# A two-layer graph kernel: its first stage rebuilt around the adjacency stream

## The chip, the cores and the metric

One core of a Trainium2 chip runs the kernel. The metric is the device time of one execution in microseconds. The cores' engines are TensorE (PE in the profile, PEld for its weight loads), VectorE (DVE), ScalarE (ACT), GpSimd (POOL) and SyncE (SP). Each has its own queue of instructions in order; SP, ACT and POOL also issue DMAs. Engines wait for each other by semaphores.

## The reference, cut to what matters

x is 4096 x 512 fp32, adj is 4096 x 4096 int32 (0 or 1, symmetric, with ones on the diagonal in these inputs). Both layers normalise their input first and add it back.

```
# layer 0: attention, 8 heads of 64
h = relu(layernorm(x)); g = (h @ W.T) by heads
e[i,j,hd] = leaky_relu(e_src[i,hd] + e_dst[j,hd], 0.2)
alpha = softmax over j, where adj + eye > 0
x = x + (sum_j alpha[i,j,hd] * g[j,hd])
# layer 1: mean over neighbours
h = relu(layernorm(x)); mask = adj > 0; deg = row sums of mask
agg = mask @ h / max(deg, 1)
x = x + relu(concat(h @ W_self + b_self, agg @ W_nb + b_nb) @ W_comb + b_comb)
```

## The kernel before, in words

There are 32 tiles of 128 rows (NT). The exponential of a leaky sum is split by its sign into two products, so that a head's attention is a masked sum of values that were scaled beforehand by exp of e_dst (bp for one sign, bm for the other). Each scaled value is kept as two fp16 numbers, a high and a low part, with a 65th column for the denominator. The masks are bytes.

The kernel is a row of blocks, each with a barrier at its end; in a block every engine has its own list.

**First block (lines 160 to 381).** SP loads W, x and the diagonal blocks of adj, then adj in 32 quarters of 2 MB (L173), two buffers. VectorE makes the statistics of all 32 tiles (L215, L218) and then, per quarter, casts adj to a bf16 mask (L259), halves it three times to count degrees (L268, L271) and copies the products of one tile out of PSUM (L277, L278). TensorE, per quarter: 32 transposes of the mask (L364), 4 transposes of the normalised tile (L370), the product with W (L376: an fp32 product of 128x512 is two instructions per 128 rows, so 8 per tile) and the scores with Wa (L378, 16 columns, 8 per tile). ScalarE normalises the tile (L318), copies its transpose (L321) and turns the transposed mask into bytes (L326), which go to DRAM as maskT in rows of 512 bytes. The self loop is put in by a separate path: the diagonal blocks are loaded, cast, transposed and written over maskT by GpSimd (L445), and their raw values are kept for layer 1 (diag_raw).

**Second block (from L420).** The maximum of e_dst (L490), its reduction across partitions on GpSimd (L451), the exponentials, and then per head the values of all tiles: val on VectorE (L512), the high part on ScalarE (L566), the low part on VectorE (L520), the store by SP (L439). Beside it TensorE multiplies W_self and W_nb with the halves of W_comb (L467 transposes, L472 the bias, L477 the products), so that layer 1 needs one product for each.

**Heads (from L604).** 4 blocks of 1024 rows times 8 heads, each with 8 groups of 4 tiles. ScalarE and VectorE make the step function of the sum's sign (L687, L723), VectorE ands and xors it with the mask (L739, L745), TensorE multiplies (L808, L810: 64 instructions a group, 130 columns). The masks of a block are loaded from maskT into mt, two blocks' worth.

**Layer 1, products (from L860).** Per tile: residual and statistics on VectorE (L899, L903), normalising on ScalarE (L989), transposes on TensorE (L1036), 24 product instructions of 512 columns into two PSUM banks, which alternate by tile between 2 and 3, and 4 and 5 (L1048). VectorE takes the self part out (L935, it raises self_ready), ScalarE the high part of the neighbour part (L1001), VectorE its low part (L938, it raises gl_ready). TensorE's products wait on both semaphores, which begin at 2:

```
    def products(t, k):                       # lines 1040 to 1043, before
        pe.wait_ge(hT_ready, t + 3)
        pe.wait_ge(self_ready, t + 1)
        pe.wait_ge(gl_ready, t + 1)
```

SP stores the self part from sf when self_ready has passed the tile.

**Last block (from L1075).** mask times h of layer 1, 64 instructions of 512 columns a tile (L1102); the masks come from maskT, their diagonal from diag_raw.

## Time and profile before

| what | us |
|---|---|
| median of 3 runs (2027.9 to 2035.44) | 2034.38 |
| the profiled execution, its own time | 2029.44 |
| its span, first to last instruction | 2027.4 |
| PE busy in the span | 1856.5 |
| DVE busy | 1359.2 |
| ACT busy | 1174.1 |

Two lines of the page give the shape, in 40 slices of 50.7 us; a digit is the busy share in tenths, DMA the mean of 16 DMA engines:

```profile
PE   2788985489999999999999999995999999999999
DMA  9799974783323523344332333337432333333310
```

The first eight slices are the two blocks before the heads: DMA is full in most of them, and PE is not. From the ninth on PE is full but for one slice, where layer 1 begins. A wait in the trace stands in brackets as idle time with the work that ended it.

### The profile page before, as it was taken

The page shows a single profiled execution, that of the slowest core. Times are in us where ns is not written, and L with a number is a line of the kernel's source. Part 1 is how long each engine was busy: PE and PEld are TensorE (multiplying, and loading weights), DVE is VectorE, ACT ScalarE, POOL GpSimd, SP SyncE. Part 2 cuts the span into 40 slices and gives each one's busy share as a digit, 9 for nine tenths or more (in the row PEclk, how much of TensorE's full clock was granted, in tenths as well). Part 3 has the DMA queues.
Part 4 walks back from the last instruction along what each step waited for, and adds up shares of the span by engine and source line. Part 5 has one row for each costly group of instructions (what it writes and reads, how often), then busy time and mean ns, then how long its engine had stood idle before and what let it go on. Part 6 is the DMA issues. An engine that isn't in the chain of part 4 may idle for free. (4 is left out here: it accounts for less than half of the span.)

```text
span 2027.4 us, 49365 instructions
## 1 busy us (share of the span) xinstructions
PE 1856.5 (92%) x21320; PEld 1424.0 (70%) x21320; DVE 1359.2 (67%) x1598; ACT 1174.1 (58%) x1378; POOL 24.8 (1%) x50
## 2 busy tenths in 40 slices
PE   2788985489999999999999999995999999999999
PEld 2566652289999999999999999982444444444444
DVE  5787777989999999999999999976653011011011
ACT  0566663498999999999999999963454000000000
POOL 0000001000000000000000000000000000000000
PEclk9999997789999999999999999997999999999999
DMA  9799974783323523344332333337432333333310
GB/s 311 277 354 340 351 252 175 279 291 101 103 87 107 188 86 109 102 143 131 107 105 85 108 104 102 94 120 235 166 130 89 126 105 96 98 105 96 98 63 21
DMA packets 190605, 306.07 MB, mean 151 GB/s; under 512 B 14368, under 2 KB 100640, under 8 KB 189536
## 3 DMA queue, kind: packets, MB, share of 16 engines
q1 hardware_dynamic: 141968, 253.91, 38.1%
q10 hardware_dynamic: 43552, 33.56, 5.0%
q0 software_dynamic: 5040, 18.09, 2.7%
q8 instruction: 15, 0.25, 0.0%
q14 instruction: 30, 0.25, 0.0%
HBM read 236.72 MB, written 68.81 MB: 151 GB/s over the span
## 5 line engine op out<-in xcount | busy, mean ns | idle before, releaser
L808 PE MATMUL PS<-vt,mp 128*128 128x130 f16 x8192 | 947.7, 218 | 19.0 <-DVE mm L745 18.2
L810 PE MATMUL PS<-vt,mm 128*128 128x130 f16 x8192 | 947.8, 221 | 0.0
L687 ACT ACTIVATE stp<-srow,bias_j 128x1024 fp8e4<-128x1024 f32 x768 | 806.6, 1150 | 82.5 <-DVE o_sb L777 73.2
L808 PEld LDWEIGHTS PS<-vt,mp 128*128 128x128 fp8e4 x8192 | 803.3, 98 | 22.2 <-issue 22.2
L810 PEld LDWEIGHTS PS<-vt,mm 128*128 128x128 fp8e4 x8192 | 781.9, 95 | 0.0
L739 DVE TENSOR_TENSOR mp<-stp,region 128x1024 int32<-128x1024 int32 x256 | 313.1, 1223 | 55.7 <-ACT stp L687 27.0
L745 DVE TENSOR_TENSOR mm<-mp,region 128x1024 int32<-128x1024 int32 x256 | 312.1, 1219 | 0.0
L1116 DVE SCALAR_TENSOR_TENSOR fin<-PS,rdeg,xs 128x512 f32<-128x512 f32 x32 | 24.0, 751 | 400.7 <-PE PS L1102 400.7
L1102 PE MATMUL PS<-gh,m1a 128*128 128x512 f16 x512 | 195.1, 381 | 3.8 <-DVEq L1109 3.8
L723 DVE TENSOR_SCALAR stp<-srow,negd_j 128x1024 uint8<-128x1024 f32 x256 | 191.4, 748 | 6.9 <-DMA srow<-s_rows_dram 6.9
L1102 PE MATMUL PS<-gl,m1a 128*128 128x512 f16 x512 | 195.1, 381 | 0.0
L1102 PE MATMUL PS<-gh,region 128*128 128x512 f16 x512 | 194.0, 379 | 0.0
L1102 PE MATMUL PS<-gl,region 128*128 128x512 f16 x512 | 194.0, 379 | 0.0
L1048 PE MATMUL PS<-fused,h1T 128*128 128x512 f16 x768 | 174.2, 384 | 0.0
L376 PE MATMUL PS<-WT,h0T 128*128 128x512 f32 x256 | 117.7, 602 | 24.2 <-ACT h0T L321 24.2
L1048 PEld LDWEIGHTS PS<-fused,h1T 128*128 128x128 f16 x768 | 74.7, 99 | 86.1 <-issue 4.7
L326 ACT ACTIVATE stage<-PS 128x1024 uint8<-128x1024 bf16 x128 | 120.6, 1036 | 2.7 <-DMA maskT_dram<-stage 2.7
L376 PEld LDWEIGHTS PS<-WT,h0T 128*128 128x128 f32 x256 | 46.0, 189 | 77.0 <-issue 69.6
L1102 PEld LDWEIGHTS PS<-gh,m1a 128*128 128x128 fp8e4 x512 | 50.3, 98 | 65.2 <-issue 5.4
L1102 PEld LDWEIGHTS PS<-gl,m1a 128*128 128x128 fp8e4 x512 | 50.3, 98 | 60.9 <-issue 1.1
L1102 PEld LDWEIGHTS PS<-gl,region 128*128 128x128 fp8e4 x512 | 50.1, 98 | 60.4
L1102 PEld LDWEIGHTS PS<-gh,region 128*128 128x128 fp8e4 x512 | 50.1, 98 | 60.4
(126 smaller groups left out, 1250.8 us busy)
## 6 DMA issues: line engine op xcount, KB each, us to landing
vt<-vals_dram SPq DMA_DIRECT2D x256, 264.0 KB, 2.7
adj_in<-in_adj_dram SPq DMA_DIRECT2D x32, 2048.0 KB, 10.1
vals_dram<-parts SPq DMA_DIRECT2D x8, 2112.0 KB, 6.9
region<-in_x_dram SPq DMA_DIRECT2D x8, 2048.0 KB, 11.0
maskT_dram<-stage ACTq DMA_DIRECT2D x32, 512.0 KB, 7.9
srow<-s_rows_dram SPq DMA_DIRECT2D x32, 512.0 KB, 4.5
region<-maskT_dram SPq DMA_DIRECT2D x16, 1024.0 KB, 9.5
xs<-x_self_dram POOLq DMA_DIRECT2D x32, 512.0 KB, 3.9
```

Source lines behind the costliest of these rows:

```text
L326: nc.scalar.activation(stage[:, q % 2, 2 * c:2 * c + 2, :], bank16(c, BF16).rearrange("p (t i) -> p t i", t=2), ACT.Copy, scale=ONE8).then ...
L376: nc.tensor.matmul(PS[:, B_H, :], h0T[:, q % 2, k, :], WT[:, k, :], start=k == 0, stop=k == FC - 1)
L687: last = nc.scalar.activation(stp[:, n % SRING, j, :].bitcast(FP8), srow[:, r % 2, :], ACT.Relu, bias=bias_j[:, h, t:t + 1], scale=BIG, sa ...
L723: nc.vector.tensor_scalar(stp[:, n % SRING, GA, :], srow[:, r % 2, :], negd_j[:, h, t:t + 1], ONE8, ALU.is_gt, ALU.mult).then_inc(dve_step ...
L739: nc.vector.tensor_tensor(words(mp[:, n % RING]), words(stp[:, n % SRING]), words(mt[:, b % 2, g * GJ:(g + 1) * GJ, :]), ALU.bitwise_and). ...
L745: nc.vector.tensor_tensor(words(mm[:, n % RING]), words(mp[:, n % RING]), words(mt[:, b % 2, g * GJ:(g + 1) * GJ, :]), ALU.bitwise_xor).th ...
L808: nc.tensor.matmul(PS[:, k, 0:VP], mp[:, g % RING, j, ks].bitcast(FP8), vt[:, t, 0:VP], start=first, stop=not first, skip_group_check=True)
L810: last = nc.tensor.matmul(PS[:, k, VS:VS + VP], mm[:, g % RING, j, ks].bitcast(FP8), vt[:, t, VS:VS + VP], start=False, stop=True, skip_gr ...
L1048: last = nc.tensor.matmul(PS[:, bank + k % 2, :], h1T[:, k % 2, hp * FC + c, :], w_parts[:, i * FC + c, wp, :], start=c == 0 and hp == wp, ...
L1102: ins = nc.tensor.matmul(PS[:, ti, :], m1_[:, j, ti * P:(ti + 1) * P].bitcast(FP8), g_[:, j, :], start=j == 0 and g_ is gh, stop=j == NT - ...
L1116: nc.vector.scalar_tensor_tensor(out=fin[:, ti % 2], in0=PS[:, ti, :], scalar=rdeg[:, bass.ds(t, 1)], in1=xs[:, ti, 1, :], op0=ALU.mult, o ...
```

## The change

Everything before the heads becomes one block.

- SP loads W, then x (its first 9 tiles into the place of the fused weights, the others into XTb), then adj in 64 halves of 1 MB, one tile of rows by 2048 columns, with three buffers; each waits for the cast three before it. After half 17 it stores the source scores (s_rows). The order of tiles begins in the middle (ORDER), so that the first four sets of 4 tiles are those of the later row blocks; they go to maskT, the last four stay in SBUF (mt), where the heads read them, and are stored after the first head's values are loaded.
- VectorE makes statistics in four batches of 8 tiles; ScalarE's root(b) stands in its list ahead of tiles 0, 5 and 10.
- TensorE transposes x tiles and makes the scores alone, first; from tile 15 on one mask tile comes after every fourth x tile. Then maximum, reduction and exponentials, with mask tiles 5 to 7 beside; then 24 periods of one mask tile and one or two tiles' products, values, high and low parts. The product with W is multiplied by bp and bm straight out of PSUM.
- Values of a pair of tiles (all heads) are stored by GpSimd's queue, 16 stores of 1088 bytes runs; GpSimd also loads the weights to be fused. The fusing comes in 18 steps beside the last six tiles' values.
- Denominators (den) are made once for all tiles. Each value row has 136 columns a sign instead of 132; the first behind the values holds 1.0. In the first head of each row block TensorE multiplies 131 columns instead of 130, and VectorE adds the two degree columns. The halving of the masks is gone.
- The diagonal is taken into the mask by one maximum with the identity on the cast tile (in every mask, layer 1's too). 4096 single elements of adj say where there was no self loop (no_loop); layer 1 subtracts them: from the degree, and, by a second VectorE operation per tile, from the self part. The copies of diagonal blocks are gone.
- In the heads VectorE reads the mask as two pieces of 128 words a row of tiles.

The core of the diff:

```diff
+                    def load_half(n):
+                        if n == 2:
+                            sp.wait_ge(w_ps, 2)
+                        if n >= 3:
+                            sp.wait_ge(cast_done, n - 2)
+                        u = slot(n)
+                        sp.dma_start(adj_in[:, n % 3], adj[u * P:(u + 1) * P, n % 2 * HALF:(n % 2 + 1) * HALF]).then_inc(adj_ld[n % 3], 16)
...
+                    for n in range(2 * MD + 2):
+                        load_half(n)
+                    sp.wait_ge(sT_ready, 1)
...
+                    for n in range(2 * MD + 2, 2 * NT):
+                        load_half(n)
...
+                    for q in range(NT // 2):
+                        pool.wait_ge(lo_ready, 4 * (q + 1))
+                        pool.wait_ge(hi_ready, 6 * (q + 1))
+                        pool.dma_start(vals[:, :, 2 * q:2 * q + 2, :].rearrange("h p t v -> p h t v"), parts[:, q % 2]).then_inc(vals_out[q % 2], 16)
...
+                    def value(t, s):
+
+                        dve.wait_ge(h_ps, t + 1)
...
+                        nc.vector.tensor_tensor(val[:, t % 2, s].rearrange("p (h d) -> p h d", h=H),
+                                                PS[:, B_H + t % 2, :].rearrange("p (h d) -> p h d", h=H),
+                                                (bp, bm)[s][:, :, t:t + 1].to_broadcast([P, H, D]), ALU.mult).then_inc(val_ready, 1)
...
+                    for m in range(NT - MD):
+                        n = 2 * (MD + m + 1)
+                        if n < 2 * NT:
+                            cast(n)
+                        for t in range(4 * m // 3, 4 * (m + 1) // 3):
+                            value(t, 0)
+                            value(t, 1)
+                            if t >= 1:
+                                rest(t - 1, 0)
+                                rest(t - 1, 1)
+                            if t >= FUSE0:
+                                for f in range(3 * (t - FUSE0), 3 * (t - FUSE0) + 3):
+                                    if f % NF > FC:
+                                        weight_rest(f)
+                        if n < 2 * NT:
+                            cast(n + 1)
+                    rest(NT - 1, 0)
+                    rest(NT - 1, 1)
...
+                    for t in range(NT):
+                        if t in (0, 5, 10):
+                            root(t // 5 + 1)
+                        transposed(t)
+                        if t + 2 < NT:
+                            normalise(t + 2)
+                        if t >= NT - 4 * MA + 3 and t % 4 == 3:
+                            stage((t - (NT - 4 * MA + 3)) // 4)
...
+                    def mask_tile(u):
+                        for n in (2 * u, 2 * u + 1):
+                            pe.wait_ge(mask_ready, n + 1)
...
+                    for m in range(NT - MD):
+                        mask_tile(MD + m)
+                        for t in range(4 * m // 3, 4 * (m + 1) // 3):
+                            product(t)
+                            if t >= FUSE0:
+                                for n in range(3 * (t - FUSE0), 3 * (t - FUSE0) + 3):
+                                    fuse(n)
...
                         nc.vector.scalar_tensor_tensor(out=sf[:, k % 2], in0=PS[:, 2 + k % 2, :], scalar=UNSCALE, in1=bias_row,
                                                        op0=ALU.mult, op1=ALU.add).then_inc(self_ready, 1)
+                        dve.wait_ge(self_ready, 2 * t + 3)
                         dve.wait_ge(gh_ready, t + 1)
+                        nc.vector.scalar_tensor_tensor(out=sf[:, k % 2], in0=PS[:, 4 + k % 2, :], scalar=own[:, bass.ds(t, 1)],
+                                                       in1=sf[:, k % 2], op0=ALU.mult, op1=ALU.add).then_inc(self_ready, 1)
...
-                        pe.wait_ge(self_ready, t + 1)
+                        pe.wait_ge(self_ready, 2 * t + 2)
```

MA is 5, MD is 8, FUSE0 is 26, NF is 9, FC is 4. self_ready still begins at 2. Four short operations on deg, rdeg and own now stand at the head of VectorE's list in the layer 1 block.

## Rows read from the trace of the kernel before

**Rows 1.** Windows: PE, PEld, DVE, ACT, POOL, granted clock, DMA share, GB/s.

```profile
0.00:47.00 47.00, 10.98 (x55) 10.91 (x56) 27.94 (x79) 2.33 (x3) 1.55 (x11) 1.00 0.98 334
...
60.00:303.70 243.70, 217.07 (x1664) 148.48 (x1664) 187.48 (x222) 161.88 (x191) 0.00 (x0) 1.00 0.95 325
...
303.70:401.00 97.30, 47.54 (x121) 24.10 (x120) 86.30 (x69) 41.28 (x26) 5.18 (x6) 0.75 0.58 224
...
414.20:1363.60 949.40, 948.56 (x16384) 946.15 (x16384) 880.38 (x919) 865.99 (x1017) 0.00 (x0) 1.00 0.37 117
...
1384.80:1579.20 194.40, 183.49 (x1009) 89.45 (x1008) 103.83 (x209) 90.23 (x127) 0.00 (x0) 0.98 0.42 142
```

**Rows 2.** Instructions in order of time, 14 to 45 us; start us, length us.

```profile
14.44 3.67 PE L339 MATMUL PS<-identf,Wl 128*128 128x128 f32 x16 [14.44 <-POOL identh L185]
...
17.91 6.84 PE L344 MATMUL PS<-a_blk,Wl 128*128 128x16 f32 x32
...
20.47 19.08 DVE L215 BATCH_NORM_STATS2 stats<-region 128x6 f32<-128x512 f32 x32
...
43.83 1.22 DVE L244 TENSOR_SCALAR fused<-fused 128x2048 bf16<-128x2048 int32 x1
```

**Rows 3.** Instructions in order of time, one quarter of the adjacency (and the first).

```profile
61.42 3.57 PE L364 MATMUL PS<-identb,mask 128*128 128x128 bf16 x32 [11.52 <-DVE mask L259]
...
77.95 1.95 PE L364 MATMUL PS<-identb,mask 128*128 128x128 bf16 x32
...
79.74 0.61 PE L370 MATMUL PS<-identf,h 128*128 128x128 f32 x4
...
80.88 3.77 ACT L326 ACTIVATE stage<-PS 128x1024 uint8<-128x1024 bf16 x4
...
81.12 3.67 PE L376 MATMUL PS<-WT,h0T 128*128 128x512 f32 x8 [0.78 <-ACT h0T L321]
...
84.63 0.96 PE L378 MATMUL PS<-Wa,h0T 128*128 128x16 f32 x8
```

**Rows 4.** Instructions in order of time, 307 to 396 us, the values.

```profile
307.26 1.74 POOL L445 DMA_DIRECT2D maskT_dram<-fused  x1 [251.52 <-POOLq L160]
...
307.29 0.36 DVE L491 TENSOR_SCALAR bias_j<-d_s 128x256 f32<-128x256 f32 x1
...
307.57 1.52 DVE L492 TENSOR_SCALAR negd_j<-d_s 128x256 f32<-128x256 f32 x1
...
318.29 0.40 POOL L451 PARTITION_ALL_REDUCE dall<-dmax  x1 [7.24 <-issue]
...
329.76 2.32 DVE L520 SCALAR_TENSOR_TENSOR parts<-parts,val 128x2080 f16<-128x2080 f16 x1
...
345.44 3.83 ACT L566 ACTIVATE parts<-val 128x2080 f16<-128x2080 f32 x2 [7.29 <-DMA vals_dram<-parts]
...
382.15 13.90 PE L477 MATMUL PS<-Wc,WpT 128*128 128x512 f32 x32
```

**Rows 5.** Busy time by stretch, around TensorE's last work before the heads.

```profile
395.00:400.00 5.00, 1.05 (x3) 0.19 (x1) 4.55 (x3) 2.37 (x2) 0.00 (x0) 0.93 1.02 433
```

**Rows 6.** Instructions in order of time, into the heads.

```profile
401.17 0.32 SPq L639 DMA_DIRECT2D srow<-s_rows_dram  x1
...
414.20 0.27 PE L808 MATMUL PS<-vt,mp 128*128 128x130 f16 x1 [18.15 <-DVE mm L745]
```

**Rows 7.** Instructions in order of time, one tile of the layer 1 products.

```profile
1503.03 5.34 PE L1048 MATMUL PS<-fused,h1T 128*128 128x512 f16 x24
...
1508.41 0.69 DVE L935 SCALAR_TENSOR_TENSOR sf<-PS,fused 128x512 f32<-128x512 f32 x1 [1.07 <-PE PS L1048]
...
1508.66 5.34 PE L1048 MATMUL PS<-fused,h1T 128*128 128x512 f16 x24
...
1509.04 0.69 DVE L938 SCALAR_TENSOR_TENSOR gl<-PS,gh 128x512 f16<-128x512 f32 x1
```

**Rows 8.** DMA issues before 420 us; size and median us to landing.

```profile
Wp<-in_L_gnn_W_self_dram SPq DMA_DIRECT2D x1, 1024.0 KB, 5.8
```

More of the change, by code:

```diff
@@ L274, in products_out @@
-                    def products_out(b, q):
-                        n = b * 4 + q
-                        dve.wait_ge(h_ps, n + 1)
-                        nc.vector.tensor_scalar(row(XH, n), PS[:, B_H, :], 1.0, None, ALU.mult).then_inc(h_copied, 1)
-                        nc.vector.tensor_copy(row(d_s, n), PS[:, B_DS, 0:2 * H]).then_inc(ds_copied, 1)
-                    def quarters(b, last):
-                        for q in range(4):
-                            if q < 3:
-                                cast(b, q + 1, b * 2)
-                            elif not last:
-                                cast(b + 1, 0, b * 2 + 2)
-                            degrees(b, q)
-                            products_out(b, q)
@@ new lines, in _, with chain @@
+                    nc.vector.tensor_scalar(bias_j[:], d_v, BIG, None, ALU.mult)
+                    nc.vector.tensor_scalar(negd_j[:], d_v, -1.0, None, ALU.mult)
+                    cast(2 * MA + 2)
+                    cast(2 * MA + 3)
+                    dve.wait_ge(sT_ps, 1)
+                    nc.vector.tensor_copy(s_T, PS[0:NT, B_T:B_T + 2, :].rearrange("t b (h p) -> t (b h) p", p=P)).then_inc(sT_ready, 1)
+                    chained = [0]
+                    def chain(ins):
+                        chained[0] += 1
+                        ins.then_inc(small, 1)
+                        dve.wait_ge(small, chained[0])
@@ new lines, in _ @@
+                        if t == 0:
+                            pe.wait_ge(w_copied, 2)
+                        scores(t)
+                        if t >= NT - 4 * MA + 3 and t % 4 == 3:
+                            mask_tile((t - (NT - 4 * MA + 3)) // 4)
+                    mask_tile(MA)
+                    pe.wait_ge(ds_ready, 1)
+                    for h in range(H):
+                        last = nc.tensor.transpose(PS[0:NT, B_T + h // 4, (h % 4) * P:(h % 4 + 1) * P], d_s[:, :, H + h], identf[:])
```

787 lines of the change are left out of this document (392 added, 395 removed).

## The prediction, made before the result was known

> **What bounds the kernel now.** I read the busy time by stage first, then each stage in order of time. There are four. The first (adjacency to transposed masks, then the values) lasts until the vector engine's last instruction at 401.0 us. TensorE starts on the attention heads at 414.2 [rows 6] and is busy 948.6 of the next 949.4 us [rows 1]: nothing done by another engine shortens that. The products of layer 1 take 194.4 us with TensorE at 183.5 [rows 1]; the reader is to see there that each tile's products follow the last tile's within 0.3 us, while VectorE still drains the tile before [rows 7]. The last stage is not touched.
>
> Inside the first stage, 243.7 us are adjacency: TensorE busy 217.1, DMA share 0.95 [rows 1]. One of 32 quarters lasts 243.7/32 = 7.6 us and its TensorE rows fill it: 1.95 for mask transposes, 0.61, 3.67 and 0.96 [rows 3]. So it is TensorE that sets it as much as DMA. Then 97.3 us of values, VectorE busy 86.3 [rows 1].
>
> **The first stage after the change**, in the order its waits force.
>
> *Start.* W and the first x quarter are 3.1 MB; at 334 GB/s [rows 1] plus start, 13.5 us. Statistics of 8 tiles: 8 x 0.60 (19.08/32 [rows 2]) + 0.9 of small work = 5.7. Only then is a_blk filled, so the Wl-a_blk matmuls (6.84 [rows 2]) end near 26.7. The copy of Wa and statistics(1) follow on VectorE: 32.6. ScalarE's root(1) stands ahead of transposed(0), so no tile moves before 33.
>
> *x tiles.* Each costs TensorE four fp32 transposes and four 16-column scores: 0.61 + 0.96 = 1.57 us at the full clock [rows 3]; at the half level 16 transposes took 3.67 and 32 such instructions 6.84 [rows 2], or 0.92 + 1.71 = 2.63. The granted clock of that stretch reads 1.00, but instruction times are those of 1.2 GHz throughout, over 10 us of unbroken work. I take the half level for the 16 tiles ahead of the first mask tile: 42 us (25 at full); the row nearest in kind and time is this one. The Trainium skill ("TensorE: Matmul & The Clock Gate", Part 1) says sustained activity releases the throttle; by that these 16 tiles would take 25 us and the sum fall by 17. This trace's 32 small matmuls disagree, the mask transposes agree.
>
> *Mask tiles between x tiles.* The first is 3.6 (61.42 [rows 3]); then four groups of four x tiles and one mask tile. Full: TensorE 8.2, ScalarE 3.77 [rows 3] plus eight passes over 512 columns at 0.48 or more (3.83 for 4160 columns [rows 4]) and their waits, so about 9. Half: 10.5 + 3.57 = 14.1. Mask transposes at 61.42 ran at half and what followed them at full, so I take the middle, 11.5: 46. Last transposes of this part: 33 + 42 + 4 + 46 = 125 (96 to 137). Adjacency is loaded only 2 MB a group there: DMA idles.
>
> *Maximum and exponentials.* Cast, d_s copy, maximum: 2.6. GpSimd's reduction: 7.6, from 311.05, when GpSimd had issued its DMAs, to 318.69 [rows 4]; 3 if much of it was left-over DMA work. Then exponentials and chain 3, stage(6) 3.8, denominators 1, stage(7) 3.8 [rows 3]: 22 (15 to 30). The value loop starts at 147. Maxima and scores were late anyway before, so only their position moves.
>
> *The value loop, 20 periods.* This decides. Per period VectorE casts the first half of the next tile, makes the values of one tile or (every third period) two, and then casts the second half. TensorE's mask_tile waits for that second half and product(t) stands behind it in the same queue; value(t) waits for product(t). So they run in series: 16 transposes 1.0, product 3.5 (8 instructions, 3.67 with their drain [rows 3]), hand-over 0.2, two values and two rests 2.5 (a 512-column VectorE operation repeats every 0.63 us [rows 7]; 2.32/4 = 0.58 from a 2080-column one [rows 4]), cast 1.22 [rows 2]: 8.5. Two tiles: 3.5 more, since product(t+1) ends after the first tile's values, giving 12.0. 14 x 8.5 + 6 x 12.0 = 191 for 26 tiles. Beside it lie ScalarE (3.77 + at most 4.0, from 3.83 for two 2080-column ones [rows 4]), the loads (a 1 MB load lands in 5.8 alone [rows 8], 8.5 are there), and DMA: 2.1 MB adjacency + 0.74 values + up to 0.5 mask = 3.4 MB, 9.7 us at 350 for the first eight periods against the mean of 9.7. Covers are thin but level.
>
> *The last four periods* also hold the fused weights: 8 transposing steps of 0.6 and 10 of 8 instructions (13.90/32 x 8 = 3.5 [rows 4]). Period by period, with VectorE's low parts behind: 20, 17.4, 8.5, and 29 for the last, whose rest(31) must still go to DRAM before the block ends, 4.5 more (issue 0.8, landing 3.7). 79. End: 147 + 191 + 79 = 417, where it was 401.
>
> *VALS from GpSimd's queue.* 16 stores and 4 weight loads leave SP for GpSimd. Beside a GpSimd DMA issue of 1.74 us, a 256-column VectorE operation took 1.52 where its twin took 0.36 [rows 4]: up to 1.2 each. I cost it at nothing, since the cast it meets has 3.4 us to spare before value(t); without that cover, 16 x 1.2 = 19. The Trainium skill ("SBUF — State Buffer", the "DVE blocks DMA" trap) says such an issue starves while VectorE holds the shared port; in that direction the stores come late by at most a cast, 1.2 us, and the sum stays. Two pairs of buffers give each store about 15 us.
>
> *Into the heads.* Before, 13.0 us from SP's srow issue to the first matmul [rows 6], with a value store and 1 MB mask loads about. Now nothing is ahead and the masks of two blocks lie in SBUF: 10.5. TensorE starts at 417.5 + 10 = 427.5: **+13 us**. The deferred mask stores (8.4 MB) stand ahead of head 1's values: 13.9 MB at 380 GB/s are 37 us + 3 from the block's start, needed at 42. Covered by 2 us; I take 0, up to 5.
>
> *Removed and not paid:* degree halving (4 VectorE operations a quarter) was beside TensorE; the diagonal's copies (some 13 us around 50) were on the path and their going is in the times above.
>
> **Heads.** One more column in 4 of 32 heads: 2048 matmuls x 0.4 ns = 1. The mask now read in runs of 128 words: 0 (taken), as other multi-level operands keep the rate; VectorE is at 880 of 949 [rows 1], so 5% on its 512 mask operations (31) would still be covered, 15% would not.
>
> **Layer 1 products.** self_ready starts at 2. Before, it rose by one a tile and TensorE's products(t) waited for t + 1: tile t-2. Now it rises by two a tile, but the wait is 2t + 2, not 2t: both operations of tile t-1. The double buffering of these banks is gone. Before, products(t) began at 1508.66, VectorE's sf at 1508.41 [rows 7]. Now they begin when sf (0.69) and the added operation behind it (0.69, gap 0.04) end, with 0.05 to wake: 1508.41 + 1.47 = 1509.88, **1.22 later**; the period goes from 5.63 to 6.85. 31 tiles: 38; less for the first three, where VectorE is late anyway, more (1.7) where no transposes stand between: about 37. Four chained small operations ahead of the first residual +1.1, one more 0.7 at the end. **+39** (33 to 43). No other wait covers this: TensorE is the bound there, and each product needs the whole delay.
>
> **Sum** against the profiled execution (2029.4 us; span 2027.4): 13 + 1 + 39 = +53, 2082. The median of the runs shown lies 5 above it, which gives 2087; I say 2085. What a measurement of this kernel can tell from no change is 0.5%, 10 us.
>
> **Rivals.**
> *A. As worked out, chance 0.67.* 2085, own range 2045 to 2130 from the first stage's parts (E 96 to 137, chain 15 to 30, port 0 to 19).
> *B. The half clock stays in the value loop, 0.13.* Idle TensorE lost its clock about 3.3 us after work that ended at 396.05 (0.93 over 395 to 400 [rows 5]). In my one-tile period TensorE rests about 3.3 us. At half a period is 1.8 + 6.9 + 0.3 + 2.5 + 1.2 = 12.7, two-tile 19.6: 295 instead of 191, 2190; with half the periods so, 2137. Against: products and transposes occupy the half-speed engine 80% of a period, and such work did raise it [rows 3].
> *C. The first stage wins what the wait loses, 0.12.* All at full clock, reduction 3 us, ends level: 369, TensorE at 380, -35; with +40 behind: 2034 to 2045. For it: x tiles at full need only that the 16-column rows be an effect of the start.
> *D. Faster, 0.08.* The stage runs at DMA's pace: W, x, adjacency, masks, values and weights are 107 MB, 306 us at 350 GB/s; with 15 of ends, 321, heads at 331, -83, and +40 behind: 1990. It decides from a first stage that ends before 354 (the 40 lost and 10 to be measurable). For it: DMA share 0.95 now. Against: it needs value periods of 8 us with both halves of a tile cast together; the series above forbids it.
> That the change does not shorten the stage at all is A itself.
>
> Chances: faster 0.08 (D), same 0.08 (most of C), slower 0.84 (A, B, the rest of C). Range 2038 to 2135: it leaves out D, part of C and the worst of B.
>
> **What would show it.** The products' start-to-start in layer 1: 6.8 with idle time released by VectorE's added operation if right, 5.6 if not. First head matmul: 427 (380 would be C, 331 D). L344-like scores at 214 ns an instruction in the x tiles, or 120. In the value loop product in series behind the second cast, 8.5 and 12 us apart, TensorE idle on the mask, VectorE idle on the product; a half clock there is B. Heads unchanged at 950. The forecast is wrong if either the layer 1 stage stays under 200 us or the first stage ends before 385.

## The result and the profile after

The changed kernel takes 2119.4 us (median of 4 runs, 2115.4 to 2121.2) against 2034.1 (median of 4, 2027.9 to 2035.4): ratio 1.042, 95% interval 1.040 to 1.045. It is slower by 4.2%. The forecast was 2085, with a range of 2038 to 2135: the direction and the range hold, but the median lies 34 us above the forecast. The profiled execution took 2115.4 us, its span 2113.7 against 2027.4 before, so 86.3 us are to be accounted for.

These are windows of the trace of the changed kernel. The columns are as in [rows 1] (busy us of PE, PEld, DVE, ACT, POOL; granted clock; DMA share; GB/s), and the stretches are: the x tiles, the 20 regular periods of the value loop, its last four periods, the heads, the products of layer 1.

```profile
33.00:80.00 47.00, 46.06 (x255) 45.66 (x256) 18.40 (x53) 27.55 (x44) 0.00 (x0) 0.54 0.32 118
146.90:364.40 217.50, 157.95 (x836) 88.41 (x834) 113.98 (x161) 111.34 (x185) 14.90 (x14) 0.86 0.80 295
364.40:446.50 82.10, 65.83 (x272) 33.66 (x272) 30.73 (x45) 31.80 (x57) 6.71 (x8) 0.97 0.39 135
457.30:1413.10 955.80, 940.28 (x16383) 938.04 (x16384) 880.53 (x923) 865.68 (x1017) 0.00 (x0) 0.99 0.37 119
1434.20:1664.90 230.70, 187.80 (x1010) 89.25 (x1010) 126.72 (x241) 90.24 (x127) 0.00 (x0) 0.98 0.32 117
```

Three stretches carry the loss. TensorE starts on the heads at 457.3 instead of 414.2 [rows 6], **+43.1**. The heads take 955.8 instead of 949.4 [rows 1], **+6.4**. From the first product of layer 1 to the first matmul of the last block it takes 230.7 instead of 194.4 [rows 1], **+36.3**. What lies between and behind them is level to 0.7 us. How far one execution can be trusted shows in five kernels whose first stage is the same up to the heads (the changed kernel, run 1 and the three of section 6, one of them with narrower value rows): their first head matmul comes at 457.3 to 462.3, the changed kernel's being the earliest, so a difference in the first stage carries an error of some 5 us. The 217.5 us of the second window are the largest item: no engine is full there, DMA stands at 0.80 and the clock at 0.86.

Here is one period of the value loop of the changed kernel in order of time (start us, length us, engine, line, what; in brackets the idle time and what ended it). L545 is the mask transposes, L553 a product of values, L296 the cast, L377 the values, L384 their low parts.

```profile
255.59 1.07 PE L545 MATMUL PS<-identb,mask 128*128 128x128 bf16 x16 [2.88 <-DVEq L303]
256.49 5.35 PE L553 MATMUL PS<-WT,XTb 128*128 128x512 f32 x8
261.68 1.06 PE L545 MATMUL PS<-identb,mask 128*128 128x128 bf16 x16
...
264.29 1.22 DVE L296 TENSOR_SCALAR mask<-adj_in 128x2048 bf16<-128x2048 int32 x1
265.62 1.07 PE L545 MATMUL PS<-identb,mask 128*128 128x128 bf16 x16 [2.88 <-DVEq L303]
...
266.52 8.78 PE L553 MATMUL PS<-WT,XTb 128*128 128x512 f32 x16
...
271.91 0.69 DVE L377 TENSOR_TENSOR val<-PS,bp 128x512 f32<-128x512 f32 x1 [4.35 <-PE PS L553]
```

The series that was forecast is there: TensorE rests 2.88 us until VectorE has cast the second half, VectorE rests 4.35 us until the product is done, and each waits for the other in turn. From 255.59 to 265.62 is a one-tile period, 10.0 us, where 8.5 was forecast. The product is 5.35 us long where the same eight instructions took 3.67 before [rows 3]. Windows of about 1 us over another such product (it runs from 355.2 to 360.4) show what happened in it; the granted clock is the third number from the end (1.00 is 2.4 GHz, 0.50 is 1.2 GHz):

```profile
354.30:355.20 0.90, 0.87 (x16) 0.87 (x17) 0.77 (x1) 0.49 (x2) 0.40 (x1) 1.00 0.00 0
355.20:356.20 1.00, 1.00 (x6) 0.62 (x4) 0.74 (x2) 1.00 (x2) 0.00 (x0) 0.72 1.12 172
356.20:357.20 1.00, 1.00 (x2) 0.34 (x1) 0.00 (x0) 0.73 (x1) 0.00 (x0) 0.50 0.85 221
...
358.20:359.20 1.00, 1.00 (x3) 0.40 (x2) 0.00 (x0) 0.00 (x0) 0.00 (x0) 0.57 0.86 337
359.20:360.40 1.20, 1.20 (x4) 0.41 (x3) 0.00 (x0) 0.00 (x0) 0.00 (x0) 1.00 1.05 438
```

Here the transposes behind the rest still run at the full clock (1.00); then the clock falls to its half level inside the product and is back about 3 us later. That costs the product 1.7 us. In other periods the clock falls earlier, and the transposes pay a part:

```profile
222.11 1.54 PE L545 MATMUL PS<-identb,mask 128*128 128x128 bf16 x16 [3.09 <-DVE mask L301]
223.45 4.89 PE L553 MATMUL PS<-WT,XTb 128*128 128x512 f32 x8
...
364.36 1.07 PE L545 MATMUL PS<-identb,mask 128*128 128x128 bf16 x16 [2.88 <-DVEq L303]
365.26 3.65 PE L553 MATMUL PS<-WT,XTb 128*128 128x512 f32 x8
```

With the transposes at 1.07 and the product at 3.65 as the full-clock lengths, transposes and product together are some 1.7 us longer in 17 of the 20 regular periods. A rest does not always bring the clock down: the periods with products at 154.5 and 280.0, and the one at 365.26 above, paid nothing.

In layer 1 one tile of the changed kernel reads as follows (compare [rows 7]):

```profile
1563.12 0.69 DVE L985 SCALAR_TENSOR_TENSOR sf<-PS,fused 128x512 f32<-128x512 f32 x1 [1.61 <-PE PS L1110]
...
1563.84 0.75 DVE L989 SCALAR_TENSOR_TENSOR sf<-PS,own,sf 128x512 f32<-128x512 f32 x1
...
1564.65 5.35 PE L1110 MATMUL PS<-fused,h1T 128*128 128x512 f16 x24 [1.13 <-DVE sf L989]
```

The products of the next tile wait for the added operation (L989): they begin 1.53 us behind the start of sf, where before they began 0.25 behind it. TensorE rests 1.13 us here in every tile, and the granted clock of the stretch is 0.98 as before: a rest of this length cost no clock.

### The profile page after: what moved, and what is told of

Read it like the earlier page. It is cut to its first block and busy times, and to the rows that moved or that the text cites. A ratio compares the mean times of both kernels' runs of the same rounds, so it can differ in the third digit from the quotient of the medians.

```text
span 2113.7 us, 48797 instructions
## 1 busy us (share of the span) xinstructions
PE 1908.6 (90%) x21288; PEld 1458.3 (69%) x21288; DVE 1278.6 (60%) x1611; ACT 1190.1 (56%) x1508; POOL 43.0 (2%) x72
## 5 line engine op out<-in xcount | busy, mean ns | idle before, releaser
L853 PE MATMUL PS<-vt,mp 128*128 128x130 f16 (+1 forms) x8192 | 939.6, 221 | 35.4 <-DVE mm L785 23.3
L855 PE MATMUL PS<-vt,mm 128*128 128x130 f16 (+1 forms) x8192 | 939.6, 221 | 0.0
L853 PEld LDWEIGHTS PS<-vt,mp 128*128 128x128 fp8e4 x8192 | 805.0, 98 | 38.5 <-issue 38.4
L855 PEld LDWEIGHTS PS<-vt,mm 128*128 128x128 fp8e4 x8192 | 805.2, 98 | 0.0
L545 PE MATMUL PS<-identb,mask 128*128 128x128 bf16 x1024 | 83.3, 249 | 73.6 <-DVEq L303 47.7
L450 ACT ACTIVATE region<-PS 128x1024 uint8<-128x1024 bf16 x128 | 122.6, 1024 | 29.9 <-PE PS L545 29.4
L545 PEld LDWEIGHTS PS<-identb,mask 128*128 128x128 bf16 x1024 | 74.9, 114 | 91.7 <-DVEq L303 52.2
L296 DVE TENSOR_SCALAR mask<-adj_in 128x2048 bf16<-128x2048 int32 x64 | 78.9, 1233 | 64.5 <-PE PS L545 54.8
L463 ACT ACTIVATE parts<-val 128x512 f16<-128x512 f32 x64 | 37.6, 630 | 113.2 <-DVE val L377 108.4
L553 PE MATMUL PS<-WT,XTb 128*128 128x512 f32 x184 | 100.6, 701 | 0.0
```

Of the source, the lines that this page charges most:

```text
L296: nc.vector.tensor_scalar(mask[:, n % 2], adj_in[:, n % 3], 0.0, None, ALU.is_gt).then_inc(cast_done, 1)
L450: nc.scalar.activation(mt[:, place % 4, j0:j0 + 8, ti * P:(ti + 1) * P], bank16(n % 2 * 2 + c, BF16).rearrange("p (j i) -> p j i", j=8), A ...
L545: last = nc.tensor.transpose(bank16(n % 2 * 2 + c, BF16)[:, j * P:(j + 1) * P], mask[:, n % 2, (c * 8 + j) * P:(c * 8 + j + 1) * P], ident ...
L553: last = nc.tensor.matmul(PS[:, B_H + t % 2, :], xt(t)[:, k * P:(k + 1) * P], WT[:, k, :], start=k == 0, stop=k == FC - 1)
L853: nc.tensor.matmul(PS[:, k, 0:n], mp[:, g % RING, j, ks].bitcast(FP8), vt[:, t, 0:n], start=first, stop=not first, skip_group_check=True)
L855: last = nc.tensor.matmul(PS[:, k, VS:VS + n], mm[:, g % RING, j, ks].bitcast(FP8), vt[:, t, VS:VS + n], start=False, stop=True, skip_grou ...
```

## The experiments

Unless a median is given, each time is that of one profiled execution. The kernel before took 2029.6 beside the runs of sections 1, 3, 4 and the single loop of section 6, and 2028.2 beside those of sections 2, 5, 7 and the narrower rows of section 6.

### 1. The wait in layer 1

```diff
- dve.sem_inc(self_ready, 2)
+ dve.sem_inc(self_ready, 4)
- dve.wait_ge(self_ready, 2 * t + 3)
+ dve.wait_ge(self_ready, 2 * t + 5)
```
(and SP's wait for the same count begins at 4 instead of 2). TensorE's wait for 2t + 2 now means tile t-2, as before the change; the added operation stays.

> The changed kernel with the count of self_ready begun at 4 instead of 2 (and SP's and VectorE's waits moved with it), so that TensorE's products(t) need tile t-2 again; the added VectorE operation stays. Theory W (the wait alone costs): layer 1 products, 230.6 us from first product to the last block in the changed kernel, come back to 195 to 197 (194.4 before), a tile repeats every 5.6 us instead of 6.9, span about 2078. Rival V (the added VectorE operation costs by itself, the wait only shows it): the stage stays above 215, with VectorE busy nearly all the time.

Measured: 2078.9 us. The layer-1 products take 191.5:

```profile
1436.80:1628.30 191.50, 183.33 (x1010) 89.34 (x1010) 126.77 (x241) 90.23 (x127) 0.00 (x0) 0.97 0.39 141
```

VectorE is as busy as in the changed kernel (126.8), so the added operation is all there, and TensorE's busy share is back. The wait was the whole of the loss in this stage, against rival V. The stage is even 2.9 us shorter than before the change; the cause of that was not looked for. The whole execution gained 36.5 and not 39, since its first head matmul came 3.1 us later, within the error named above.

### 2. The same wait, put into the kernel before

```diff
- pe.wait_ge(self_ready, t + 1)
+ pe.wait_ge(self_ready, t + 2)
```

> The kernel before with one edit: the layer-1 products of tile t wait for the count t+2 and not t+1 of the normalised tiles. Theory W (the wait alone is what layer 1 lost): the count t+2 stands for the next tile's first part, so the products and VectorE's tile come in series; the stage grows from 194.4 by 0.9 to 1.2 us a tile, to 223 to 233, without the degree operation that the change added. Rival O (wait and the added operation each cost a part): the stage grows by 5 to 20 only. Heads 949 and the first head matmul 414 under both.

(The count that is waited for is self_ready, which rises by one a tile here and begins at 2: t + 2 means that sf of tile t-1 is done. The text above calls it the count of the normalised tiles, which it is not.)

Measured: 2044.6 us; the stage takes 211.6, **+17** and not +29 to +39. Theory W as written here falls, and the number lies in the rival's range. The rows say what the wait brings:

```profile
1481.13 0.69 DVE L935 SCALAR_TENSOR_TENSOR sf<-PS,fused 128x512 f32<-128x512 f32 x1 [2.47 <-PE PS L1048]
...
1481.93 5.34 PE L1048 MATMUL PS<-fused,h1T 128*128 128x512 f16 x24 [0.39 <-issue]
...
1487.30 0.69 DVE L935 SCALAR_TENSOR_TENSOR sf<-PS,fused 128x512 f32<-128x512 f32 x1 [2.54 <-PE PS L1048]
```

A tile repeats after 6.17 us here, 5.62 before, 6.92 after the change. So the wait brings sf (0.69) into the series, 0.55 a tile once the 0.15 to 0.25 of before are taken off, and the added operation another 0.75. With the wait undone the same operation costs nothing (run 1). So the rival's reading that each costs a part does not hold either: 17 for the wait alone, nothing for the operation alone, 36 for both. The operation costs only where the wait puts it into the series.

### 3. Both casts ahead of the values

```diff
  if n < 2 * NT:
      cast(n)
+     cast(n + 1)
  for t in range(4 * m // 3, 4 * (m + 1) // 3):
...
- if n < 2 * NT:
-     cast(n + 1)
```

> In the value loop VectorE casts both halves of the next tile ahead of the values, so that TensorE finds the mask of its next tile ready. Theory S (mask, product, values and second cast stand in series): one-tile periods fall from 10.0 to 8 to 9 us and two-tile ones from 13.4 to 9 to 10, where DMA or TensorE becomes the bound; the 20 periods take 175 to 190 us instead of 219, span about 2078. Rival D (DMA sets the periods already): they stay at 219 within 5 us, and VectorE's idle time moves to the casts, waiting for adjacency loads.

Measured: 2069.8 us, the first head matmul at 413.4, **-43.9**. A window over the value loop:

```profile
150.00:250.00 100.00, 85.29 (x486) 47.99 (x484) 66.78 (x94) 61.65 (x103) 7.11 (x7) 0.91 0.98 383
```

The 20 periods take some 165 us instead of 217.5, less than the 175 to 190 expected. Of these 52 us, 44 arrive at the heads: the loop began 3.2 us later, and the last four periods and the way into the heads took 5.6 more.

The DMA share went from 0.80 to 0.98: the loop now runs at the pace of its loads, and what VectorE's cast waits for is a load (40.2 us in 18 waits). Nothing was taken out of the work: the two halves of a tile only stand one behind the other now. So the order of the casts was the cause of the slow loop (theory S; rival D falls), and with the other order the changed kernel's first stage ends where the old one did.

### 4. The rest of TensorE filled

Three unused products of 512 columns (their result goes to a bank that nothing reads) stand ahead of the second half's transposes in 19 periods:

```diff
  for n in (2 * u, 2 * u + 1):
+     if n % 2:
+         for _ in range(filler):
+             nc.tensor.matmul(PS[:, 7, :], identf[:], WT[:, 0, :], start=True, stop=True)
```

> Three idle fp32 products of 512 columns (2.6 us at the full clock, result read by nobody) on TensorE between the two halves of a mask tile, in periods 1 to 19 of the value loop, where TensorE rested 2.9 us. Theory C (the rest brings the granted clock down, and the following product pays for it): the product's 5.3 us go to 3.6, a one-tile period goes from 10.0 to 8.4, a two-tile one from 13.4 to 11.9, 20 periods from 219 to about 188, more work in less time; the clock of the stretch reads 0.98 or more. Rival: the product is slow for another reason (its operands, DMA traffic): periods stay at 10.0 and 13.4 or grow by up to 1.

Measured: 2107.0 us, the first head matmul at 438.2, **-19.1**, with more work and every wait in its place. One-tile periods of 8.3 us and two-tile ones of 11.8, near the 8.5 and 12.0 of the prediction:

```profile
263.88 2.79 PE L542 MATMUL PS<-WT,identf 128*128 128x512 f32 x6
266.93 1.07 PE L548 MATMUL PS<-identb,mask 128*128 128x128 bf16 x16 [0.26 <-DVEq L303]
267.84 3.65 PE L556 MATMUL PS<-WT,XTb 128*128 128x512 f32 x8
```

The rest is 0.26 us instead of 2.88, and the product is back at 3.65. From the loop's first product to the last regular period's end it is 188.7 us instead of 217.4, so the loop gained 28.7, about 17 times 1.7. The same wait had a second price in the clock. At the heads 19.1 of it are left, since the loop began 4.9 us later and the last four periods, which have no filling, took 4.8 more with the way into the heads. The whole execution gained only 8.4: its heads took 965.6 us with the changed kernel's code for them (more on this spread in section 6).

### 5. Filling beside the x tiles

The product stands behind each tile's scores.

```diff
  last.then_inc(ds_ps, 1)
+ nc.tensor.matmul(PS[:, 7, :], identf[:], WT[:, 0, :], start=True, stop=True)
```

> The changed kernel with one unused product of 512 columns added behind each tile's scores (its result goes to a bank that nothing reads). In the changed kernel TensorE works at 0.54 of the clock through the x tiles, although it is nearly always busy there: 1.09 us for a tile's four transposes, 1.73 for its scores' start to start, 2.45 a tile. Theory K (the clock is low because of what the engine does there, products of 16 columns): the added product lifts the granted clock between 40 and 80 us above 0.9, the transposes take some 0.6 us, the tile with its extra product (0.9 at full clock) stays at 2.2 to 2.6, and the last transposes of this part end within 3 us of 124. Rival T (the clock is low at the start of the kernel whatever is done): the clock stays near 0.5, the extra product costs 1.8 us, the tile takes 4.0 to 4.3 and the first head matmul comes 15 to 25 us after 457.

Measured: 2145.2 us, the first head matmul at 487.9, **+30.6**. Neither theory holds throughout. The first tiles took 4.3 us each (half-speed lengths and the added work); from some 49 us on every length is that of the full clock:

```profile
52.30 0.60 PE L528 MATMUL PS<-identf,val 128*128 128x128 f32 x4
52.74 0.96 PE L534 MATMUL PS<-Wa,fused 128*128 128x16 f32 x8
53.55 1.10 PE L537 MATMUL PS<-WT,identf 128*128 128x512 f32 x2
```

A tile is 2.19 us there, against 2.45 in the changed kernel with less work in it (its rows, same stretch):

```profile
50.99 1.09 PE L528 MATMUL PS<-identf,val 128*128 128x128 f32 x4
51.88 1.73 PE L534 MATMUL PS<-Wa,fused 128*128 128x16 f32 x8
53.44 1.09 PE L528 MATMUL PS<-identf,val 128*128 128x128 f32 x4
```

So it is what TensorE does there, and not the start of the kernel alone, that keeps these tiles at half speed. Among the mask tiles from 75 us on the filling did harm: TensorE now waits for ScalarE (2.57 us at 95.89), runs at half speed behind it, and the added products cost 2.05 each. What it would do in the x tiles alone was not tried; from the rows it would be level at best, since the first mask tile came at 74.2 instead of 70.6.

### 6. The heads' 6.4 us

Three kernels change only the heads. The first has one loop over the 32 heads, all of 131 columns:

```diff
- with pe.Fori(0, NB) as b:
-     head(b * H, VP + 1)
-     with pe.Fori(1, H) as h:
-         head(b * H + h, VP)
+ with pe.Fori(0, R) as r:
+     head(r, VP + 1)
```

> TensorE's heads in one loop over all 32 with 131 columns in each, instead of a loop over 4 blocks with one head written out and an inner loop over 7. Theory L (leaving the inner loop costs TensorE a stall of about 3 us and a spell of the half clock behind it at three places, and every head's end 0.5 us): heads fall from 955.8 us to about 940, though 28 heads have one column more (14336 x 0.4 ns = 6 us dearer). Rival (the stalls come from waiting for data, a later degree sum or values behind the mask stores): the stalls of 3 us stay at the ends of heads 8, 16 and 24 and heads take 960.

The second keeps the nested loops and sets the value rows back to 132 columns a sign (VS = VP + 2 instead of VP + 6):

> The changed kernel with value rows of 132 columns a sign instead of 136, so that the second sign's values start 264 bytes into a row (as before) and not 272. In the changed kernel 886 matmuls of 130 columns fit in 50 us wherever no head ends, against 868 to 872 in the same stretches of the kernel before. Theory A (the start of the row's second half sets it): the stretches fall back to about 870 and the heads grow from 955.8 to some 969 us. Rival B (something else in the changed kernel, such as the mask's reading in two pieces on VectorE or the loop's form): 886 stays and the heads take 955 to 957. The rest of the kernel: layer-1 products 231 and the first head matmul 457 under both.

The third has one head of 131 columns and then a loop over 31 heads of 130. It leaves out the degrees of the last three row blocks, and is there for the timing alone:

> The changed kernel with the heads as one head of 131 columns and then one loop over 31 heads of 130 columns, in place of four blocks of one and seven; the degrees of the last three row blocks are therefore not computed (what is stored for them is the first block's). It tells the two parts of the heads' 955.8 us apart. Theory L (the nested loop costs the stalls, the column costs the rest): without nesting the 0.5 us at head ends and the 3 us at block ends go, 130 columns at the wider rows run at 886 a 50 us (56.4 ns), 16384 of them in 925, so the heads take 930 to 935; the 131st column then costs 14 to 18 us in the run where all heads carry it (948.3). Rival: the 56.4 ns came with the nested loop (or with the stalls), and the heads stay near 948.

| kernel | loops | columns read, of a row of | heads, us |
|---|---|---|---|
| before | one | 130 of 132 | 949.3 |
| row width undone | nested | 130 of 132, four heads 131 | 962.6 |
| changed kernel | nested | 130 of 136, four heads 131 | 955.8 |
| one loop of 131 | one | 131 of 136 | 948.3 |
| one loop of 130 | one | 130 of 136, one head 131 | 941.0 |

These are single executions, and the other runs say how far they hold. The two kernels with the heads of before took 949.3 and 949.5, and the four with one loop of 131 columns 947.6 to 948.5. The five with the changed kernel's heads took 952.8 to 965.6, four of them at most 956.0. Read in pairs: the 131st column costs 7.3 us where all heads read it (948.3 - 941.0), so 0.9 in four of them. The wider rows give 8.5 back with one loop (949.3 - 941.0, and 0.2 for the one head of 131); the pair with nested loops gives 7 (962.6 - 955.8), but that lies inside the spread of such kernels. The nested loops cost 12 to 14 (962.6 - 949.3 and 955.8 - 941.0, each less the 131st column in the heads that have it in addition), and up to 24 in the kernel of 965.6. So 14.1 for the loops and 0.9 for the column less 8.5 for the rows make 6.5, which is the 6.4 of above; but these are differences of the same few runs, and their sum is no check on them. The whole execution of the single loop was only 2.6 us faster than the changed kernel, because its first head matmul came at 460.6.

What the rows do is seen without the head ends: between 820 and 870 us, the trace has 886 matmuls of the changed kernel and 869 of the kernel with 132 columns a sign. The third run's forecast of 930 to 935 missed, since some half a microsecond of idle time stayed at 15 of the head ends without the nesting too. TensorE's loading of weights (PEld) shows it: its idle time with nothing to wait for ("issue") in the kernel before, the changed kernel and the third run, from 460 or 470 us on:

```profile
PEld PS L808 <- issue: 3.2, 16, 0.3
...
PEld PS L853 <- issue: 17.7, 15, 3.5
...
PEld PS L853 <- issue: 9.6, 15, 0.7
```

Where the nesting shows is at the ends of a block's eight heads. The changed kernel:

```profile
697.15 0.27 PE L853 MATMUL PS<-vt,mp 128*128 128x131 f16 x1 [3.13 <-ACT acc L735]
```

PEld stands idle for 3.27 us at the same place by "issue". The row puts TensorE's wait down to a copy on ScalarE (L735), but the kernels with one loop have the same copies and, once the first head runs, no rest longer than 0.7 us, so it is the loop. The page of the profile puts the instruction queue q8 at 61 packets, where it is 15 before and 27 with one loop. That the inner loop's instructions are fetched anew there fits both numbers; it was not shown by itself. Behind such a rest the clock falls again: windows over two of the three block ends (the third reads 0.88) and one ordinary stretch. These spells differ between executions of the same heads, which is a part of the 965.6 above: from 670 to 720 us the clock of that kernel reads 0.93, the changed kernel's 0.97.

```profile
697.00:707.00 10.00, 9.85 (x145) 9.88 (x146) 6.89 (x9) 8.63 (x9) 0.00 (x0) 0.83 0.35 120
...
1177.00:1187.00 10.00, 10.00 (x137) 10.00 (x136) 5.54 (x7) 7.07 (x7) 0.00 (x0) 0.77 0.10 29
1187.00:1197.00 10.00, 10.00 (x177) 10.00 (x175) 9.01 (x10) 6.54 (x7) 0.00 (x0) 1.00 0.37 113
```

### 7. The three edits together

Runs 1, 3 and the single loop of 131 in one kernel.

> The changed kernel with three edits together: the layer-1 products wait one count earlier, both halves of a tile are cast ahead of its values, and the heads run in one loop with 131 columns throughout. If the three savings are independent they add: 36.5 (wait), 44 (casts), 7.5 (loop), so 2115 less 88 is 2027 for the profiled execution against 2029 to 2030 of the kernel before. Rival: the casts free the value loop only down to the pace of the adjacency's DMA, as in the run with the casts alone, so nothing more comes there, but the parts do not hinder one another; a sum that misses by more than 4 us would show an interaction.

Measured: 2022.3 us, beside 2028.2 for the kernel before: the forecast sum was 2027, and the text took a miss of more than 4 us for an interaction. The miss is 4.8, and the stages do not show one: first head matmul at 411.4, heads 947.9, layer-1 products 191.3, each within 2 us of what its edit gave alone (413.4, 948.3, 191.5). The sum had taken 36.5 for the wait, the gain of a whole execution, where the stage had gained 39. The kernel is level with the one before, within what one run can tell. What is left in the first stage stands at its end:

```profile
380.83 10.46 PE L577 MATMUL PS<-XTb 128*128 128x512 f32 x24
...
392.57 1.29 DVE L384 SCALAR_TENSOR_TENSOR parts<-parts,val 128x512 f16<-128x512 f16 x2
...
394.15 0.89 POOL L246 DMA_DIRECT2D vals_dram<-parts  x1 [20.16 <-DVE parts L384]
...
400.75 0.33 SPq L674 DMA_DIRECT2D srow<-s_rows_dram  x1
```

The last tile's low parts (L384) stand behind the last weights in VectorE's list, their store goes out at 394, and TensorE is idle from 391 to 411. Before 320 us DMA is full, behind it half empty.

### 8. The work of the stage spread anew

On top of the three edits: two values to a mask tile instead of four to three, so that the values end eight mask tiles early; the 18 fusing steps beside those last mask tiles; and, in the first form, two products ahead of the loop.

```diff
- for t in range(4 * m // 3, 4 * (m + 1) // 3):
-     product(t)
-     if t >= FUSE0:
-         for n in range(3 * (t - FUSE0), 3 * (t - FUSE0) + 3):
-             fuse(n)
+ for t in range(2 * m + 2, min(2 * m + 2+ 2, NT)):
+     product(t)
+ for n in FUSE.get(m, ()):
+     fuse(n)
```
This is the first form; its products 0 and 1 stand ahead of the loop. FUSE gives 3, 2, 2, 2, 4, 2, 2 and 1 steps to m = 15 to 22. VectorE's and ScalarE's lists are cut the same way (range(2m, 2m + 2)), the second half of W_comb gets a place of its own, and GpSimd loads each half of W_comb ahead of the weights that it is multiplied with.

> The three edits (wait, casts, one loop) and one more: the first stage's work is spread otherwise over the last 24 mask tiles. The values go two tiles to a mask tile (so they end eight mask tiles earlier), two products run ahead of the loop in TensorE's gap behind the scores, and the 18 steps of the fusing lie beside the last eight mask tiles, where before they and ten idle us stood behind the last product. In the run of the three edits TensorE was busy 206 of the 261 us from 150 us to the first head matmul, DMA was full until 320 and half empty behind it. Theory B (the stage is then bounded by TensorE's own work): some 203 us of it from 150, so its last work ends near 350 and the first head matmul comes some 20 us later, at 368 to 380 against 411.4; the execution takes 1985 to 1995 against 2022. Rival (the values' stores, two tiles to each mask tile now, take the DMA from the adjacency stream, which is already at 0.98 of it): the two-value periods take 10.5 us or more, the stage ends near 375, the execution 2005 to 2015.

Measured: 2057.3 us (median of 4), ratio 1.012 (1.008 to 1.016) to the kernel before: slower by 35 us than without this edit, and for neither of the reasons given. Its rows:

```profile
239.85 1.95 PE L547 MATMUL PS<-identb,mask 128*128 128x128 bf16 x32
...
241.02 1.23 DVE L300 TENSOR_SCALAR mask<-adj_in 128x2048 bf16<-128x2048 int32 x1 [7.64 <-PE PS L547]
...
243.86 0.68 DVE L381 TENSOR_TENSOR val<-PS,bp 128x512 f32<-128x512 f32 x1
...
245.20 8.83 PE L555 MATMUL PS<-WT,XTb 128*128 128x512 f32 x16 [3.40 <-DVE val L381]
...
253.87 1.95 PE L547 MATMUL PS<-identb,mask 128*128 128x128 bf16 x32
```

It is the change's own fault again, by another door. With two products ahead, a product waits for values that VectorE makes behind two casts, and the casts wait for this tile's transposes: transposes, casts, value, products in series, 14.0 us a period, a rest of 3.40 and half-speed spells in the products (8.83 for two).

> The kernel of the run c2 without the two products that ran ahead of the loop. In c2 a period of two values took some 14 us: with two products ahead, the next product waits for a value that VectorE makes behind the casts, and the casts wait for this mask tile's transposes, so transposes, casts, value and products stood in series (TensorE idle 3.4 us before each pair of products, and about 57 us in all), at a clock of 0.8 to 0.9. Theory Q (the lead of two products is what turned the overlap into a series): without it a product waits for the value of the tile before, made long ago, and the casts go beside two products of 3.65; a two-value period is then 1.95 + 7.3 = 9.3 us, the products end near 300, TensorE's last work near 350, the first head matmul at 368 to 382 and the execution takes 1985 to 1998. Rival D (two values a mask tile ask too much of the DMA, 2 MB of adjacency and 1.1 MB of values a period, 8.3 us at 383 GB/s): periods of 10.5 us or more and an execution of 2005 or more.

The second form differs only in `range(2 * m, min(2 * m + 2, NT))` on TensorE too, with no product ahead. Measured: **1995.7 us** (median of 5, 1994.8 to 1996.2), ratio 0.982, interval 0.980 to 0.984: faster than the kernel before by 1.8%, and 5.8% below the changed kernel's 2119.4. The first head matmul comes at 386.7, five us behind the range given, since the loop is not TensorE's throughout (133 of 148 us, DMA share 0.94):

```profile
152.00:300.00 148.00, 133.25 (x686) 73.18 (x685) 107.00 (x156) 88.80 (x169) 14.83 (x17) 0.95 0.94 361
```

Theory Q holds: the lead of two alone was worth 60 us of the first stage (447.1 against 386.7). Rival D has a small part: undisturbed periods last 8.9 us (from the products at 242.74 to those at 260.45, two periods), but in the whole stretch ScalarE waits 56.3 us in 11 waits until a store has freed a buffer of values, and four of these waits reach TensorE, 14.7 us in all:

```profile
ACT parts L466 <- DMA vals_dram<-parts: 56.3, 11, 12.5
...
PE PS L547 <- ACT region L453: 14.7, 4, 6.8
```

A third pair of these buffers would be the next thing to try; it was not tried.

## Why the prediction was right, and where it missed

The direction and the range were right, and the largest sure term was right for the reason given. The steps in their order:

**x tiles: right.** Forecast 33 for their start, 2.63 us a tile, 75 for the first mask tile, 125 for the end of this part; measured 32.1, 2.45, 70.6 and 124.1. Half-speed lengths throughout the 16 tiles, as taken from [rows 2]. The end is in part luck: the 16 tiles took 38.5 us where 42 were forecast, and the four groups behind them 50 where 46 were, so two misses of 4 us cancelled. The other weight that was laid against it, 25 us for 16 tiles at the full clock, did not come about. The Trainium skill ("TensorE: Matmul & The Clock Gate", Part 1) says that sustained activity releases the throttle. This trace does not bear that out for this work: from 50 to 75 us TensorE was busy for 25.00 of 25 us at a granted clock of 0.50. Run 5 agrees with it for other work in the same place.

**Maximum and exponentials: right in the sum** (147 forecast for the start of the loop; its first products begin at 146.9, and at 148.2 to 151.8 in the other kernels with the same code up to there). The part for GpSimd's reduction was wrong: 7.6 us were taken, and the reduction is 0.48 us long at 127.2, with no engine idle for it; casts and mask tiles filled the time instead.

**The value loop: the step that failed.** The mechanism was right, the series of transposes, product, values and second cast, and its undoing (run 3) gave back 44 us. Its size was not: one-tile periods of 10.0 and two-tile ones of 13.4 instead of 8.5 and 12.0, so 217.5 instead of 191 in all, **+27**. The failed term is "product 3.5": it was priced at the full clock, and was 5.35. Rival B had the cause, with a rest of about 3.3 us in a period (2.88 measured), but as all or nothing: 12.7 at half speed throughout, and against it "such work did raise it". What came is between: the clock falls at the start of the work behind the rest or up to a microsecond into it, and is back some 3 us later. Run 4 shows it, and puts the periods at 8.3 and 11.8, where the sum had 8.5 and 12.0. The forecast took its one row on this ([rows 5], 0.93 over 5 us) as a sign of a rare case, and should have charged the periods that rest for it. By the lengths measured here, 17 periods by 1.7 us are 29, against the 27 that were missing. (The sum's mean period is 191/20 = 9.55, not 9.7 as the DMA check has it, so the cover for the loads was thinner than it says; with every rest in place the DMA share stayed at 0.80.)

**The last four periods: right**, 82 against 79. **Into the heads: right**, srow's issue at 446.8 and the first matmul at 457.3, 10.5 us as forecast. **GpSimd's queue at nothing: right**: a cast that ran beside one of its issues took 1.29 to 1.33 us instead of 1.22, so 0.1 and not the 1.2 of the worst case, and with the clock restored (run 4) the periods are those of a sum that had no term for it.

**Heads: +1 forecast, +6.4 measured.** One column more was priced rightly (7.3 in all heads, so about 1 in four). The mask's two pieces on VectorE cost nothing, as taken (880.5 us busy against 880.4). What the nested loops do to TensorE (12 to 14) and what wider rows give (some 8) stood in no term. Both were missed, and that they half cancelled is luck. The diff shows the new loop, and the page of the profile before has the row to ask about (q8, 15 packets); it entered no term.

**Layer 1: right**, +39 forecast (33 to 43), +36.3 measured, with 6.92 us a tile where 6.85 was forecast. Run 1 gives it all back. Run 2 adds what the text did not say: 0.55 us of it is the wait and 0.75 the added operation, and only together.

So 86 = 43 + 6 + 36, where the sum had 53 = 13 + 1 + 39: 30 of the 33 missing us are in the first stage, 27 of them in the value loop, where the clock behind a rest was not charged.

## What to carry to other kernels

When two engines take turns, a rest on TensorE can be paid twice, once as idle time and once in the clock of the work behind it. Rests of 2.9 to 3.4 us were paid twice here in most periods; rests of 1.1 us a tile in layer 1 were not. Look for the wait that makes the turns, and order each engine's list so that what the other needs next stands ahead of what it needs later: moving one cast was worth 44 us here, and letting two products run ahead cost 60, with not one instruction more or less. When a semaphore comes to be raised twice for each tile, its start and every waiting count have to be redone: 2t + 2 in place of 2t cost 36 us in a place where every instruction was otherwise the same or covered.

## What the runs showed of the hardware that was not expected

- The granted clock can read 1.00 over work that runs at half speed. From 40 to 60 us the changed kernel reads 0.50 and the kernel of run 3 reads 1.00; their x tiles take the same 1.09 and 1.73 us. Of the ten kernels with these tiles as they stand in the change, five read 0.50 there and five 1.00. Near the start of a trace the lengths of instructions decide, not the clock's row.
- Transposes of 128 columns and products of 16, without a gap for 25 us (50 to 75), stayed at half speed; with one product of 512 columns a tile among them the same engine was at the full clock from some 49 us on, 16 us into the tiles.
- After a rest of 2.9 to 3.1 us the clock fell in 17 of 20 periods, at the start of the work behind it or up to a microsecond into it, and rose again after some 3 us; each time it cost some 1.7 us. The same rest at 364.36 cost nothing.
- Value rows of 136 columns instead of 132 made matmuls of 130 columns faster: 886 against 869 in 50 us, 56.4 against 57.5 ns each. The 131st column in every head took most of this back (heads of 948.3 us against 941.0).
- With nested loops TensorE stood some 3 us at each block's end, with a half-clock spell behind it; with one loop it did not.
